# A small memset on GpSimd behind each indirect gather of the first three graph layers

## The chip, the cores and the metric

The kernel runs on one core of one Trainium2 chip. The metric is the device time of one execution in microseconds (us). The engines are called as the profile calls them: PE is TensorE (PEld its weight load), DVE is VectorE, ACT is ScalarE, POOL is GpSimd, SP is SyncE.

## What is computed

A graph of 6250 nodes with 128 features and 106,250 edges (src to dst), sorted by dst. Three graph convolutions follow each other (layers 0, 1, 2 below), then one message-passing step (layer 3):

```
msg_sum = segment_sum(x[src], dst, N)            # layers 0, 1, 2
agg = msg_sum / maximum(deg, 1)[:, None]
out = agg @ W_l.T + b_l + x @ W_r.T              # relu after 0 and 1; h2 = h2 + h1

msg_in = concatenate([nodes[src], edge_features], axis=1)      # layer 3
messages = silu(msg_in @ mw1 + mb1)
aggregated = segment_sum(messages, dst, N)
updated = silu(concatenate([nodes, aggregated], axis=1) @ uw1 + ub1) @ uw2 + ub2
return nodes + updated
```

In front of the convolutions and of layer 3 stands a layer norm with relu, and each of the two parts is added to its input.

## The kernel before

The edges are cut into tiles of 128 and blocks of three tiles (BT = 3), 277 blocks in all. x[src] is made in two ways. For a first, dense share of the edges, TensorE multiplies the node features by counts of how often each source occurs for each destination: the counts are built in layer 0 (L1111, L1114, from compares of DVE at L1627 and L1622), written to memory, and read back in each layer (L1150 in layer 0, L1142 in layers 1 and 2 after a cast at L560). For the rest, the rows are gathered: POOL issues one indirect DMA per tile (L844), which takes 128 row numbers from `src_sb` and brings 128 rows of `table[l]` into `gath`. TensorE then sums the three tiles of a block into at most 31 destinations with a one-hot matrix made by DVE at L1572 (`sum_block`, matmuls at L1095 and L1099 in layer 0, L1092 in the other layers). DVE adds the result to `acc` (L1582).

Layer 0 gathers 117 blocks (351 gathers of 768 bytes a row), layers 1 and 2 gather 77 blocks each (231 gathers of 512 bytes a row), and layer 3 gathers 253 blocks (759 gathers); its other 24 blocks are fetched by TensorE from on-chip rows.

The order on each engine is written out by hand. TensorE interleaves blocks with dense steps by ticks (`ticks`, `block_tick`), each block at a fixed place among the dense steps; since an engine takes its instructions in order, a block whose rows have not landed holds all that stands behind it. POOL's program in a layer is only the gathers, one after the other. `gath` holds seven blocks (LAPS = 7); before block n POOL waits in L840 until TensorE has summed block n-7 (semaphore `block_summed`), and TensorE waits in `sum_block` for `gathered[place]`. `apart(pool)` is an increment of a semaphore that nobody waits for. The first gather of a layer can start only when the table of the layer is written (L826), the table needs all results of the layer before, and these need its last block: what a layer loses, the next one starts later.

The POOL part of the change stands in the loop of L832 to L847. Between the layers POOL has a few subtractions and memsets (L778, L786, L794), and a look at the flag `left_flag` (L799), which is zero here, so that the loops over left edges are skipped.

Of the kernel before, what the change touches and what calls it, by code (L numbers as in the profile page):

```python
# [26 lines left out]
BF16 = mybir.dt.bfloat16  # L27
# [7 lines left out]
P = 128  # L35
# [12 lines left out]
BT = 3  # L48
# [49 lines left out]
BLOCKS_BEFORE = [sum(BLOCKS[:l]) for l in range(5)]  # L98
# [63 lines left out]

EARLY = 3
LAPS = 7
FETCH_EVERY, FETCH_FROM, COPY_AFTER, FETCH_LAG = 11, 4, 12, 16
NFETCH = (NB - 1 - FETCH_FROM - FETCH_LAG) // FETCH_EVERY + 1
FETCHED = [FETCH_FROM + FETCH_LAG + FETCH_EVERY * k for k in range(NFETCH)]
# [73 lines left out]
def slot(l, n):  # L241

    g = BLOCKS_BEFORE[l] + (n if l < 3 else GATHERED.index(n))
    return g % LAPS, g // LAPS


def after(eng, sem, value):

    if value > 0:
        eng.wait_ge(sem, value)  # L250
# [13 lines left out]
def gnn_kernel(nc, x, src_t, src_row, dst_t, dst_first, tile_first, edge_T, WlT, bl, WrT, mw1, mb1, uw1, ub1, uw2, ub2, out):  # L264
    with ExitStack() as ctx:
        def sb(name, shape, dt=F32):
            return ctx.enter_context(nc.sbuf_tensor(name, shape, dt))

        def sem(name):
            return ctx.enter_context(nc.semaphore(name))  # L270
# [12 lines left out]
        def place(size):  # L283

            placed.append(placed[-1] + -(-size // 32) * 32)
            return placed[-2]

        region_at = place(2 * (PIECES + PAIRS + LOWS + DEGS))
        parts_at = place(2 * NTILE * 3 * D)
        gath_at = place(2 * LAPS * BT * 3 * D)  # L290
        key_at, low_at, group_rel_at, place_row_at = place(4 * NC), place(2 * NC), place(2 * R0 * RG * GT), place(4 * (NC // BT))
# [6 lines left out]
        def over(name, shape, dt, at):  # L298

            return nc.alloc_sbuf_tensor_at(name, shape, dt, offset=at)  # L300
# [37 lines left out]

        gath_all = over("gath", [P, LAPS * BT * 3 * D], BF16, gath_at)
        gath_parts = gath_all[:, :].rearrange("p (t m) -> p t m", t=LAPS * BT)  # L340
        gath = gath_all[:, 0:LAPS * BT * 2 * D].bitcast(F32).rearrange("p (t d) -> p t d", t=LAPS * BT)
        onehot = sb("onehot", [P, HOTS, BT, W])
# [15 lines left out]

        tail_at = gath_at + 4 * LAPS * BT * D
        unit_at = units_at + [key_at, key_at + UNIT, tail_at, tail_at + UNIT]  # L360
# [69 lines left out]
        flag_ready = sem("flag_ready")  # L430
        gathered = [sem(f"gathered{s}") for s in range(LAPS)]
        onehot_ready = sem("onehot_ready")
        block_summed = sem("block_summed")
        added = sem("added")
        lowhot_ready = sem("lowhot_ready")
# [43 lines left out]
        def cols(c, n):  # L479
            return slice(c * CH, c * CH + n * P)  # L480
# [20 lines left out]
        def new_rows(c, q, n):  # L501

            return (rows if c % ROWS < 2 else xin)[:, c % 2, 0:n]
# [242 lines left out]
        @block.gpsimd  # L746
        def _(pool):
            nc.gpsimd.memset(ident[:, :], 0.0).then_inc(const_built, 1)
            nc.gpsimd.memset(ones, 1.0).then_inc(const_built, 1)
            nc.gpsimd.memset(ones_h[:, :], 1.0)  # L750
            nc.gpsimd.memset(eps_col[:, :], EPS).then_inc(const_built, 1)
            nc.gpsimd.iota(iota_i, pattern=[[1, KS]], base=0, channel_multiplier=0).then_inc(const_built, 1)
            pool.wait_ge(const_built, 4)
            nc.gpsimd.affine_select(out=ident[:, :], in_=ident[:, :], compare_op=ALU.not_equal, fill=1.0, base=0,
                                    pattern=[[-1, P]], channel_multiplier=1).then_inc(const_built, 1)

            def first_rest(s, of, to):

                def stage(c, q, n):
                    pool.wait_ge(s["part0_ready"], c + 1)  # L760
                    after(pool, s["parts_ready"], c - 1)
                    after(pool, s["part1_ready"], c - 1)
                    nc.gpsimd.tensor_tensor(to[:, q, 0:n], of(c, q, n), parts[:, c * JC:c * JC + n, 0, :], ALU.subtract).then_inc(s["rest_ready"], 1)
                return stage

            def third_part(s, of):

                def stage(c, q, n):
                    pool.wait_ge(s["part1_ready"], c + 1)
                    nc.gpsimd.tensor_tensor(parts[:, c * JC:c * JC + n, 2, :], of[:, q, 0:n], parts[:, c * JC:c * JC + n, 1, :],  # L770
                                            ALU.subtract).then_inc(s["parts_ready"], 1)
                return stage

            def low_half(s):

                def stage(c, q, n):
                    pool.wait_ge(s["high_ready"], c + 1)
                    nc.gpsimd.tensor_tensor(halves[:, c * JC:c * JC + n, 1, :], new_rows(c, q, n), hn[:, q, 0:n], ALU.subtract).then_inc(s["half1_ready"], 1)  # L778
                return stage

            def zero(s):

                def stage(c, q, n):
                    pool.wait_ge(s["z_mm"], c + 1)
                    end = NA if c == NCH - 1 else (c + 1) * CH
                    nc.gpsimd.memset(acc[:, 0, c * CH:end], 0.0).then_inc(acc_zeroed, 1)  # L786
                return stage

            def at_least_one(c, q, n):

                if c == 0:
                    pool.wait_ge(st[1]["sums_done"], 1)
                to = acc[:, 1, cols(c, n)]
                nc.gpsimd.tensor_scalar(to, to, 1.0, None, ALU.max).then_inc(st[1]["degree_ready"], 1)  # L794

            def left_edges(l):

                pool.wait_ge(flag_ready, 1)
                n_left = pool.value_load(left_flag[0:1, 0:1], min_val=0, max_val=EP)  # L799
                with pool.If(n_left > 0):  # L800
                    s = lf[l]
                    with pool.Fori(0, NT) as t:
                        pool.wait_ge(s["idx"], 16 * t + 16)
                        apart(pool)
                        pool.indirect_dma_start(
                            out=gath_left if l > 0 else gath_left_parts, out_offset=None, in_=table[l],
                            in_offset=bass.IndirectOffsetOnAxis(ap=idx_left[:, 0:1].bitcast(U32), axis=0),
                        ).then_inc(s["gathered"], 16)

            nc.gpsimd.memset(shared[:, :].bitcast(F32), 0.0).then_inc(starts_ready, 1)  # L810
            nc.gpsimd.memset(acc[:, 0, :], 0.0).then_inc(acc_zeroed, NCH)
            pool.wait_ge(edges_in, 64)
            for l in range(4):
                if l == 0:
                    staggered((1, third_part(st[0], rest_rows)), (0, first_rest(st[0], kept_rows, rest_rows)))
                    pool.wait_ge(st[0]["parts_ready"], NCH)
                    pool.wait_ge(st[0]["turned"], NCH)
                    nc.gpsimd.memset(acc[:, 1, :], 0.0).then_inc(degree_zeroed, 1)
                elif l == 1:
                    for c in range(DIRECT):  # L820
                        at_least_one(c, c % 2, JC)
                    staggered((3, low_half(st[1])), (0, zero(st[1])))
                elif l == 2:
                    staggered((3, low_half(st[2])), (0, zero(st[2])))

                for q, done in enumerate(table_in[l]):  # L826
                    pool.wait_ge(done, written(l, q))
                if l > 1:
                    left_edges(l)
                if l == 3:  # L830
                    nc.gpsimd.iota(source_col_i[:, :], pattern=[[P, NTILE]], base=0, channel_multiplier=1).then_inc(const_built, 1)
                for n in range(BLOCKS[l]) if l < 3 else GATHERED:  # L832
                    place, _ = slot(l, n)

                    if l == 3:
                        ordinal = GATHERED.index(n)
                        if ordinal >= LAPS:
                            pool.wait_ge(pre_ready, GATHERED[ordinal - LAPS] + 1)
                    else:
                        after(pool, block_summed, BLOCKS_BEFORE[l] + n - LAPS + 1)  # L840
                    apart(pool)
                    for j in range(BT):
                        t = BT * (FIRST[l] + n) + j
                        pool.indirect_dma_start(  # L844
                            out=(gath if l > 0 else gath_parts)[:, BT * place + j, :], out_offset=None, in_=table[l],
                            in_offset=bass.IndirectOffsetOnAxis(ap=src_sb[:, t:t + 1].bitcast(U32), axis=0),
                        ).then_inc(gathered[place], 16)  # L847
                if l < 2:
                    left_edges(l)

# [1072 lines left out]
```

## Time and profile before

| | |
|---|---|
| median of 3 executions | 2369.03 us (2367.98 to 2372.13) |
| the profiled execution's own time | 2367.98 us |
| its span, first to last instruction | 2366.2 us |
| PE busy | 2075.7 us (88%) |
| POOL busy | 1655.9 us (70%), of it 1555.3 in the 1572 gathers |
| DVE busy | 1468.7 us (62%) |
| ACT busy | 1136.4 us (48%) |
| mean granted clock of PE | 0.947 of full speed |

A gather's busy time on POOL is the time in which its descriptors are made, not that in which rows move. The rows move later, and TensorE waits for their landing. "Issue" as a releaser means that an engine stood idle while the profile shows nothing it waited for. Averages over the span mix the four layers, which have different limits; a stretch of one layer tells more.

### The profile page before, as it was taken

The page shows a single profiled execution, that of the slowest core. Times are in us where ns is not written, and L with a number is a line of the kernel's source. Part 1 is how long each engine was busy: PE and PEld are TensorE (multiplying, and loading weights), DVE is VectorE, ACT ScalarE, POOL GpSimd, SP SyncE. Part 2 cuts the span into 40 slices and gives each one's busy share as a digit, 9 for nine tenths or more (in the row PEclk, how much of TensorE's full clock was granted, in tenths as well). Part 3 has the DMA queues.
Part 4 walks back from the last instruction along what each step waited for, and adds up shares of the span by engine and source line. Part 5 has one row for each costly group of instructions (what it writes and reads, how often), then busy time and mean ns, then how long its engine had stood idle before and what let it go on. Part 6 is the DMA issues. An engine that isn't in the chain of part 4 may idle for free.

```text
span 2366.2 us, 44471 instructions
## 1 busy us (share of the span) xinstructions
PE 2075.7 (88%) x13062; PEld 1633.0 (69%) x13062; DVE 1468.7 (62%) x4334; ACT 1136.4 (48%) x2077; POOL 1655.9 (70%) x1666
## 2 busy tenths in 40 slices
PE   1489999999799999899999879899989889999987
PEld 0235555444378777487777658889988888888876
DVE  8878778877533333634444457667676667676764
ACT  4777777766487777687677532111111111111111
POOL 4477777777377777577766157777777777777775
PEclk9689999999899999999999979999999999999997
DMA  4389999898588778487787544434444444444432
GB/s 124 113 284 310 294 307 308 298 298 284 184 249 278 249 246 257 121 285 245 229 250 236 167 139 121 116 109 123 123 113 118 114 123 113 114 119 117 119 108 54
DMA packets 270042, 447.23 MB, mean 189 GB/s; under 512 B 34148, under 2 KB 219815, under 8 KB 263143
## 3 DMA queue, kind: packets, MB, share of 16 engines
q1 hardware_dynamic: 206680, 267.00, 37.0%
q0 software_dynamic: 55920, 114.62, 16.8%
q10 hardware_dynamic: 7200, 62.72, 6.7%
q8 instruction: 109, 1.79, 0.3%
q14 instruction: 133, 1.09, 0.1%
HBM read 363.79 MB, written 80.42 MB: 188 GB/s over the span
## 4 chain that ended last, share of the span: by engine, by line
POOL 36%; PE 33%; issue 14%; DVE 9%; DMA 3%; ACT 2%; DVEq 1%; POOLq 0%; ACTq 0%
POOL gath L844 35%; PE bank L1142 13%; PE bank L1150 6%; PE bank L1092 4%; PE bank L1111 3%; DMA gath<-table,src_sb 3%; PE bank L1192 2%; DVE region L1627 1%; PE bank L1177 1%; PE bank L1095 1%; PE bank L1114 1%; PE bank L1212 1%; ACT shared L967 1%; PE bank L1239 1%; PE bank L1161 1%
## 5 line engine op out<-in xcount | busy, mean ns | idle before, releaser
L844 POOL DMA_INDIRECT gath<-table,src_sb x1572 | 1555.3, 989 | 499.4 <-issue 457.7
L1142 PE MATMUL bank<-unit,halves 128*128 128x500 f32 x1960 | 509.3, 407 | 17.6 <-ACT unit L560 12.5
L560 ACT CAST unit<-region 128x500 fp32r<-128x500 f16 x840 | 453.7, 606 | 106.3 <-PE bank L1142 103.2
L1030 ACT ACTIVATE msg<-msg 128x384 f32<-128x384 f32 x277 | 145.2, 524 | 733.9 <-DVE msg L1670 679.2
L1192 PE MATMUL bank<-source_hot,last_halves 128*128 128x384 f32 x2352 | 494.8, 356 | 0.0
L930 ACT CAST shared<-bank 128x490 f32 x600 | 373.8, 623 | 142.7 <-PE bank L1114 108.5
L1142 PEld LDWEIGHTS bank<-unit,halves 128*128 128x128 f32 x1960 | 362.0, 193 | 92.6 <-ACT unit L560 21.8
L1698 DVE TENSOR_SCALAR source_hot<-source_f,source_col 128x384 fp32r<-128x384 f32 x1176 | 422.6, 422 | 2.1 <-PE bank L1192 1.4
L1192 PEld LDWEIGHTS bank<-source_hot,last_halves 128*128 128x128 f32 x2352 | 414.5, 196 | 3.8 <-issue 2.9
L1582 DVE TENSOR_TENSOR acc<-acc,bank 128x31 f32 (+1 forms) x548 | 105.3, 192 | 371.3 <-PE bank L1092 254.1
L1150 PE MATMUL bank<-region,parts 128*128 128x500 f16 x1176 | 318.1, 378 | 10.1 <-DVE dense_sum L1593 10.1
L1092 PEld LDWEIGHTS bank<-onehot,msg 128*128 128x128 f32 x1662 | 231.3, 201 | 135.9 <-ACT msg L1030 129.3
L1092 PE MATMUL bank<-onehot,msg 128*128 128x31 f32 x1662 | 230.2, 276 | 95.4 <-ACT msg L1030 83.5
L1670 DVE TENSOR_TENSOR msg<-bank,gath 128x384 f32<-128x384 f32 x253 | 140.5, 555 | 245.9 <-issue 166.4
L1177 PE MATMUL bank<-mw,region 128*128 128x128 f32 x1518 | 242.5, 299 | 0.9 <-DVE shared L1745 0.9
L1111 PE MATMUL bank<-region 128*128 128x490 bf16 x600 | 220.2, 395 | 20.6 <-DVE region L1627 13.0
L1627 DVE TENSOR_SCALAR region<-iota_h,key 128x540 bf16<-128x540 f16 x600 | 216.0, 395 | 28.2 <-PE bank L1114 25.3
L1177 PEld LDWEIGHTS bank<-mw,region 128*128 128x128 f32 x1518 | 203.0, 203 | 7.0 <-issue 7.0
L1150 PEld LDWEIGHTS bank<-region,parts 128*128 128x128 bf16 x1176 | 90.9, 100 | 90.9 <-issue 13.0
L1092 PEld LDWEIGHTS bank<-onehot,gath 128*128 128x128 f32 x924 | 124.4, 191 | 38.4 <-issue 29.2
L1572 DVE TENSOR_TENSOR onehot<-iota_f,rel 128x93 f32<-128x93 f32 x548 | 136.5, 251 | 0.3 <-issue 0.2
L1111 PEld LDWEIGHTS bank<-region 128*128 128x128 bf16 x600 | 59.2, 99 | 106.1 <-DVE region L1627 27.7
(164 smaller groups left out, 1686.6 us busy)
## 6 DMA issues: line engine op xcount, KB each, us to landing
region<-counts SPq DMA_DIRECT2D x196, 875.0 KB
counts<-shared ACTq DMA_DIRECT2D x50, 1225.0 KB
region<-in_edge_T SPq DMA_DIRECT2D x138, 384.0 KB
gath<-table,src_sb POOLq DMA_INDIRECT x1572
table<-shared SPq DMA_DIRECT2D x36, 256.0 KB, 2.3
table<-parts SPq DMA_DIRECT2D x12, 384.0 KB, 2.6
source_row<-in_src_row SPq DMA_DIRECT2D x24, 192.0 KB, 3.7
acc<-in_x SPq DMA_DIRECT2D x12, 256.0 KB, 5.1
```

The lines of the kernel that those rows point to most:

```text
L560: copy(units[h][:, :].rearrange("p (b n) -> p b n", b=RG), ring[:, q, :, h * G:(h + 1) * G]).then_inc(done, 1)
L844: pool.indirect_dma_start(out=(gath if l > 0 else gath_parts)[:, BT * place + j, :], out_offset=None, in_=table[l], in_offset=bass.Indirec ...
L930: counted = nc.scalar.copy(stage[:, g % 2, :, bass.ds(at, CW)], count_bank(t))
L1030: nc.scalar.activation(msg[:, n % NMSG], msg[:, n % NMSG], ACT.Silu).then_inc(msg_ready, 1)
L1092: mm = nc.tensor.matmul(summed_in(l, n)[:, 0:W], of, onehot[:, n % HOTS, j, :], start=(j == 0), stop=(j == BT - 1))
L1111: mm = nc.tensor.matmul(count_bank(t), low_of(t), pairhot[:, t % NPAIR, 0:KW].rearrange("p (h w) -> p h w", h=NTILE), start=True, stop=(t ...
L1142: mm = nc.tensor.matmul(sum_bank(ordinal), halves[:, hi, a, :], units[h][:, :], start=(hi == 0 and a == 0), stop=(hi == NTILE - 1 and a == 1))
L1150: mm = nc.tensor.matmul(sum_bank(ordinal)[:, 0:g * G].rearrange("p (b n) -> p b n", b=g), parts[:, hi, a, :], ring[:, q, 0:g, h * G:(h + 1 ...
L1177: mm = nc.tensor.matmul(edge_bank(n)[:, j * D:(j + 1) * D], efT[:, h % NEF, t * P:(t + 1) * P], mw[:, 1, :], start=True, stop=True)
L1192: mm = nc.tensor.matmul(bank[7][:, 0:BT * P], last_halves[:, h, a, :], source_hot[:, y % NHOT, :], start=(h == 0 and a == 0), stop=False)
L1627: nc.vector.tensor_scalar(pairhot[:, t % NPAIR, :], iota_h[:, :], key[:, t:t + 1], None, ALU.is_equal).then_inc(pairhot_ready, 1)
L1698: nc.vector.tensor_scalar(source_hot[:, y % NHOT, :], source_f[:, k % 2], source_col[:, h:h + 1], None, ALU.is_equal).then_inc(source_hot_ ...
```

## The change

After each gather of layers 0, 1 and 2, POOL now fills a tile of its own, 128 partitions by 128 bf16 elements, with zeros. Nothing reads that tile. Each memset counts up a new semaphore, and each waits for it to have reached the number of memsets before it.

```
+EARLY_REST = 128
...
+        early_rest = sb("early_rest", [P, EARLY_REST], BF16)
+        early_rested = sem("early_rested")
...
                         ).then_inc(gathered[place], 16)
+                        if l < 3:
+                            after(pool, early_rested, BT * (BLOCKS_BEFORE[l] + n) + j)
+                            nc.gpsimd.memset(early_rest[:, :], 0.0).then_inc(early_rested, 1)
```

`after(eng, sem, value)` is a wait for at least that value, and nothing for the value 0. POOL's order before, from the last memset of layer 0's preparation through the gathers of layer 0 to the work of the layer behind them:

```order
L770 TENSOR_TENSOR parts<-gath,parts 128x128
L818 MEMSET acc 128x6372
L844 DMA gath<-table,src_sb 128x384 x351
L799 TENSOR_LOAD left_flag
L799 ISA x2
L800 COMPARE_AND_BRANCH
```

and POOL's order of the changed kernel from the same place (its lines are numbered 3 higher):

```order
L773 TENSOR_TENSOR parts<-gath,parts 128x128
L821 MEMSET acc 128x6372
L847 DMA gath<-table,src_sb 128x384
L853 MEMSET early_rest 128x128
L847 DMA gath<-table,src_sb 128x384
L853 MEMSET early_rest 128x128
L847 DMA gath<-table,src_sb 128x384
```

A memset stands behind each of the 351 gathers, and in the same way behind each of the 231 of layer 1 and of layer 2, 813 in all. The 759 gathers of layer 3 stand as before, and the instructions of the other engines keep their order.

## Rows read from the trace of the kernel before

**Rows 1.** The page of the kernel before: the chain that ended last, by engine.

```profile
POOL 36%; PE 33%; issue 14%; DVE 9%; DMA 3%; ACT 2%; DVEq 1%; POOLq 0%; ACTq 0%
```

**Rows 2.** Busy time by stretch: layers 0, 1 and 3.

```profile
core 0: us, PE busy (x) PEld busy (x) DVE busy (x) ACT busy (x) POOL busy (x), PEclk, DMA share, GB/s
115.00:612.00 497.00, 463.89 (x3802) 237.15 (x3802) 385.66 (x1105) 351.40 (x564) 372.48 (x352) 0.97 0.88 293
...
662.00:957.00 295.00, 278.25 (x1413) 232.08 (x1413) 92.15 (x306) 221.82 (x410) 218.83 (x231) 0.98 0.83 259
...
1377.00:2366.00 989.00, 889.42 (x5792) 837.65 (x5791) 667.29 (x2059) 189.03 (x366) 743.71 (x759) 0.94 0.41 115
```

**Rows 3.** POOL gathers, layers 0, 1, 2: busy, mean ns; idle, releasers.

```profile
L844 POOL DMA_INDIRECT gath<-table,src_sb x351 | 372.0, 1060 | 107.3 <-issue 98.3 <-PE bank L1099 9.1
...
L844 POOL DMA_INDIRECT gath<-table,src_sb x231 | 218.8, 947 | 71.5 <-issue 66.7 <-PE bank L1092 3.4 <-DMA table<-shared 1.4
...
L844 POOL DMA_INDIRECT gath<-table,src_sb x231 | 220.7, 956 | 89.0 <-issue 64.1 <-PE bank L1092 24.9
```

**Rows 4.** Timeline of POOL: start, duration; ends of layer 1 and within layer 2.

```profile
950.12 0.94 POOL L844 DMA_INDIRECT gath<-table,src_sb  x1 [0.30 <-issue]
...
1113.48 1.01 POOL L844 DMA_INDIRECT gath<-table,src_sb  x1 [0.30 <-issue]
```

**Rows 5.** Timeline of TensorE: blocks at three places in layers 1 and 2.

```profile
956.80 0.75 PE L1092 MATMUL bank<-onehot,gath 128*128 128x31 f32 x6
...
1126.51 0.75 PE L1092 MATMUL bank<-onehot,gath 128*128 128x31 f32 x6
...
1337.75 0.75 PE L1092 MATMUL bank<-onehot,gath 128*128 128x31 f32 x6
```

**Rows 6.** Chain in time: start, duration (DMA: issue to landing; POOLq: sequencer).

```profile
578.80 1.23 POOLq L799
...
585.59 7.50 DMA gath<-table,src_sb
...
935.14 6.33 DMA gath<-table,src_sb
```

**Rows 7.** Gathers (L844) in three stretches: min/median/max ns, first and last start.

```profile
L844 POOL DMA_INDIRECT gath<-table,src_sb x351: 942/947/2777, 115.7 to 593.6; - x176
...
L844 POOL DMA_INDIRECT gath<-table,src_sb x12: 942/952/1394, 579.1 to 593.6; - x12
...
L844 POOL DMA_INDIRECT gath<-table,src_sb x88: 940/944/1425, 1004.9 to 1114.8; - x88
```

**Rows 8.** The block matmuls of L1099 in layer 0, the same view.

```profile
L1099 PE MATMUL bank<-onehot,ones_h x351: 176/177/188, 145.3 to 600.6; 128*128 128x31 bf16 x176
```

**Rows 9.** Timeline of POOL at the end of layer 0.

```profile
586.85 1.39 POOL L844 DMA_INDIRECT gath<-table,src_sb  x1 [0.30 <-issue]
...
593.65 1.15 POOL L844 DMA_INDIRECT gath<-table,src_sb  x1 [0.30 <-issue]
```

**Rows 10.** Timeline of POOL at the start of the kernel and of layer 0.

```profile
0.75 0.20 POOL L748 MEMSET ident<- 128x128 f32 x1 [0.29 <-POOLq L1917]
...
1.04 0.20 POOL L750 MEMSET ones_h<- 128x128 bf16 x1
1.18 0.09 POOL L751 MEMSET eps_col<- 128x1 f32 x1
...
2.06 0.29 POOL L754 TENSOR_SCALAR_AFFINE_SELECT ident<-ident 128x128 f32<-128x128 f32 x1 [0.17 <-POOL region L752]
...
110.04 5.45 POOL L818 MEMSET acc<- 128x6372 f32 x1
115.66 1.23 POOL L844 DMA_INDIRECT gath<-table,src_sb  x1 [0.17 <-issue]
```

**Rows 11.** VectorE's groups by form, in layers 0 and 1.

```profile
L1627 DVE TENSOR_SCALAR region<-iota_h,key 128x540 bf16<-128x540 f16 x561 | 197.0, 387 | 25.1 <-PE bank L1114 22.7 <-DVE acc L1612 0.2
...
L560 DVE CAST unit<-region 128x500 fp32r<-128x500 f16 x67 | 45.0, 671 | 25.0 <-PE bank L1142 24.2
```

## The prediction

> **What bounds the kernel now.** I read the chain that ended last first: POOL has 36% of it, TensorE 33%, and "issue" another 14% [rows 1]. So I cut the span at the layers [rows 2]. In the three that the change touches, 351, 231 and 231 gathers are issued [rows 3]. The table shows TensorE busy 464 of 497 us in layer 0 and 278 of 295 in layer 1: nearly full, so a second question is needed, who would be late if POOL took a little more.
>
> POOL's pace answers it. In layer 1 a gather takes 0.947 us in the mean [rows 3], and in front of it lie 0.30 us of "issue" [rows 4]: one every 1.25 us. 231 times 1.25 is 289 us: the time from the first gather at 662.1 to the last one's end at 951.1. POOL never rests in this layer; its waits for TensorE are 3.4 us in all [rows 3]. At the end the margin is thin: the last gather ends at 951.06, its block's matmuls start at 956.80 [rows 4, 5], 5.7 us later, and the chain shows a gather's landing at 6.33 us, 22 us before that [rows 6].
>
> Layer 0 is the same with a longer start. The first gather starts at 115.7, the last one at 593.6 [rows 7]; 477.9 us over 350 steps is 1.365 us a gather. Mean duration is 1.060 us, against a median of 0.947 [rows 3, 7]: some gathers are stretched. POOL waits 9.1 us for TensorE. The 117 blocks of TensorE (351 matmuls of L1099, three each) run from 145.3 to 600.6 [rows 8], 3.92 us a block, while POOL needs 4.10 (three times 1.365): POOL starts far ahead and has lost its lead by the end. Its last gather ends at 594.8 (593.65 + 1.15), the last block's last matmul starts at 600.6, and the chain shows a landing of 7.50 us just before [rows 6, 8, 9]. There is no spare time left here.
>
> Layer 2 is different: POOL waits 24.9 us for TensorE [rows 3], because other work lies between the blocks.
>
> **What the change adds.** After each of 351 + 231 + 231 = 813 gathers, POOL gets one memset of 128x128 bf16 and a wait for the memset before. Nothing is removed, and no other engine's order changes. Nobody but POOL waits for the new semaphore.
>
> *The memset's own time.* The trace has the same shape once: L750, 0.20 us long, but in a queue: three memsets of this width start at 0.75 (then one that is left out) and 1.04, and what follows starts at 1.18. Three steps in 0.43 us are 0.143 us each; I use 0.145 [rows 10]. Between two gathers lie 0.30 us, between a memset and a gather 0.17 us (110.04 + 5.45 to 115.66) [rows 10]. No row shows a memset behind a gather. The cheapest reading is that it fits in the 0.30 us: 0 added. The dearest is that a gather keeps its 0.30 us behind it, and then come 0.20 us of memset and 0.17 us to the next gather: 0.37 us added. I take 0.145 us, the pace at which memsets follow each other: the 0.30 us in front of a gather look like its own preparation (0.17 us of it show behind a memset), which then simply begins later.
>
> *The wait.* Memset k waits for memset k-1, which is a whole gather older (at least 0.94 us). Where POOL waits for its own previous result the trace has 0.17 us of reaction (L754) [rows 10], which the gather between covers: cost 0. Behind the waiting memset stands only the next gather. POOL's queue today reads far ahead: it is at the load of L799 at 578.80 [rows 6], with 12 gathers still to start [rows 7]; now it reads one gather ahead, and one is enough as long as reading an instruction takes less than a gather's 0.94 us. If that cover were gone, the price is at most another 0.17 us per gather, which is within the bound of 0.37.
>
> *The neighbour in layer 0.* Here VectorE runs 561 compares of L1627, 128x540 in 387 ns, 197 us of the 485 us window (41%). In layer 1 its copy of 128x500 takes 671 ns [rows 11], so L1627 runs in a faster mode. Layer 0 is also where gathers are stretched, by 1.060 - 0.947 = 0.113 us in the mean. A memset that arrives during such a compare (41%) and waits for half of it (0.19 us) costs 0.08 us more. Bounds: 0, and the whole 0.39 us every time.
>
> The row shows stretched gathers only beside fast compares; the Trainium skill (SBUF — State Buffer, Who interferes with whom) has the rule for it: VectorE in a 2-port mode and a GpSimd operation exclude each other for the whole instruction, and the second to come blocks fully. It speaks against my small 0.08: if it held for every memset, the dear end would apply. The trace agrees with the direction (1.060 beside 0.947 us) and not with a block on every operation, since the median gather of layer 0 is as short as layer 1's.
>
> *The sum, layer by layer.* Layer 0: 351 x (0.145 + 0.08) = 79 us, all of it on the path, since POOL is late there already. Layer 1: 231 x 0.145 = 33.5 us, less about 2 us of margin at its end (5.7 us against landings that I put at about 4 us when fewer share the queues) = 31.5 us. Layer 2: what counts is the block with the smallest margin early on, before TensorE falls behind. The 29th block's last gather, the 87th, ends at 1114.49 and its matmuls start at 1126.51 [rows 4, 5, 7], a margin of 12.0 us, of which 5 are landing (estimate from the 6.33 us of rows 6 and the 5.7 us above). 87 x 0.145 = 12.6 us, less 7 = 5.6 us late. The remaining memsets are paid out of the 24.9 us that POOL waits there. Layer 3 has no memset and only starts later. Together 79 + 31.5 + 5.6 = 116 us.
>
> The profiled execution took 2367.98 us (span 2366.2), the median is 2369.03, 1 us more, which I neglect: 2367.98 + 116 = **2484 us**. TensorE's clock is not in the sum: it was granted 0.97 and 0.98 in layers 0 and 1 [rows 2]. TensorE will wait more there (464 us of work in 576 us), and a somewhat lower clock would still be hidden behind POOL.
>
> **Rivals.**
> 1. *Serial handling.* Every memset costs 0.37 us. Layer 0: 130 us; layer 1: 85.5 - 2 = 83.5; layer 2: POOL alone would need 231 x (1.25 + 0.37) = 374 us from 1004.9, and with 5 us of landing it ends 46 us behind the last block's 1337.75 [rows 5]. 260 us: 2628 us. For it: the 0.17 us behind L818. Against it: memsets themselves follow at 0.145 us.
> 2. *The memset is locked out in layer 0 by a whole compare each time.* 351 x (0.145 + 0.387) = 187 us, with 31.5 and 5.6: 224 us, 2592 us. For it: stretched gathers. Against it: the median gather is not stretched. This is the Trainium skill's port rule of above at its strongest.
> 3. *Not slower: the memset disappears in the 0.30 us between gathers.* Place: POOL between two gathers. If that idle time is a hand-over in which the engine can work, nothing is added: 2368 to 2372 us. It decides below 0.008 us a gather, as 582 gathers of layers 0 and 1 times 0.008 is 4.7 us, 0.2% of the time, about what a measurement of this kernel tells from no change. For it: "issue" is idle time by the profile. Against it: it is 0.30 us in front of gathers of any length [rows 4, 9], as work of a fixed size would be.
> 4. *Faster.* The spacing keeps gathers away from compares, and their stretch (351 x 0.113 = 40 us) goes while the memsets are hidden: 2330 us. Both must be true together.
>
> **How the numbers follow.** Forecast 0.76, with its own range 2426 to 2545 (0.10 us a gather without disturbance: 35 + 21 + 2 = 58 us; 0.20 us with 0.13 more in layer 0: 116 + 44 + 12 = 172 us, and 5 for the rest). Serial 0.08, locked out 0.07, hidden 0.07, faster 0.02. The range 2426 to 2600 takes in the forecast and the second rival and leaves the others out. Slower 0.91, same 0.07, faster 0.02.
>
> **What would show it.** In the changed profile a group of 813 memsets on POOL, about 0.2 us each, most of its idle time "issue". Starts of consecutive gathers in layer 1 at 1.39 to 1.40 us, not 1.25 (hidden) and not 1.62 (serial). In layer 0 about 1.59 us in the mean; 1.9 would be the lock. Layer 1 gets 31 to 34 us longer, layer 2 under 10, layer 3 keeps its 989 us. TensorE waits for gathers in layers 0 and 1, most of its new idle time. The forecast fails if pitch in layer 1 does not move, if TensorE's idle time is spent elsewhere than in L1092 and L1095, or if layer 3's length moves by more than 10 us.

## The result and the profile after

The changed kernel takes 2424.09 us (median of 4 runs, 2419.51 to 2429.55), the kernel before 2368.51 us beside it: a ratio of 1.0236, 95% interval 1.0209 to 1.0264. The change makes the kernel slower by 50 to 63 us, 55.6 us between the two medians. The direction and the place were as forecast, the size was half: 2484 us was said, and 2424 lies 2 us below the range.

The profiled execution took 2415.55 us, less than the other four of the changed kernel, with a span of 2413.6, 47.4 us more than before. The page of the changed kernel, its busy times and the chain by engine:

```profile
span 2413.6 us, 45284 instructions
## 1 busy us (share of the span) xinstructions
PE 2083.5 (86%) x13062; PEld 1628.3 (67%) x13062; DVE 1477.5 (61%) x4334; ACT 1136.1 (47%) x2077; POOL 1845.1 (76%) x2479
...
POOL 61%; issue 15%; PE 13%; DVE 6%; ACT 2%; DMA 2%; DVEq 0%; POOLq 0%; ACTq 0%; SPq 0%
```

TensorE executes the same 13062 matmuls (busy 2083.5 us, before 2075.7); the chain now runs through POOL for 61% instead of 36% [rows 1]. POOL by layer, in the view of [rows 3] (x number of instructions | busy us, mean ns | idle us, releasers):

```profile
L847 POOL DMA_INDIRECT gath<-table,src_sb x351 | 370.3, 1055 | 57.7 <-issue 57.5 <-PE bank L1105 0.2
L853 POOL MEMSET early_rest<- 128x128 bf16 x351 | 84.0, 239 | 0.1
...
L847 POOL DMA_INDIRECT gath<-table,src_sb x231 | 220.1, 953 | 38.7 <-issue 38.2 <-PE bank L1098 0.5
L853 POOL MEMSET early_rest<- 128x128 bf16 x231 | 51.0, 221 | 0.1
...
L847 POOL DMA_INDIRECT gath<-table,src_sb x231 | 222.7, 964 | 39.6 <-issue 38.6 <-PE bank L1098 1.0
L853 POOL MEMSET early_rest<- 128x128 bf16 x231 | 51.0, 221 | 0.1
```

The three pairs are layers 0, 1 and 2. Add busy and idle time of each, and compare with [rows 3]. Layer 0: 370.3 + 84.0 + 57.7 = 512.0 us against 372.0 + 107.3 = 479.3, 32.7 us more. Layer 1: 309.8 against 290.3, 19.5 us more. Layer 2: 313.3 against 309.7, 3.6 us more, and the idle time that ended with TensorE went from 24.9 to 1.0 us there. Not all of the 24.9 was waiting, since each such gap holds the usual 0.305 us as well: 89.0 us of idle time less 231 times 0.305 leaves 18.5 us of real waits, and most of the memsets was paid from them. By the same working layer 0 had none: 107.3 us is 351 times 0.305. Note the idle time: in layer 1 it fell from 71.5 to 38.7 us. The memsets took 51.0 us of POOL, but 32.8 us of that were idle before.

How the loss reaches TensorE is in its waits, changed kernel, layers 0 and 1 (us in total, times, longest):

```profile
PE bank L1101 <- DMA gath<-table,src_sb: 32.4, 23, 5.1
...
PE bank L1098 <- DMA gath<-table,src_sb: 27.3, 31, 2.4
```

and the same two lines of the kernel before:

```profile
PE bank L1095 <- DMA gath<-table,src_sb: 6.7, 7, 2.2
...
PE bank L1092 <- DMA gath<-table,src_sb: 16.6, 24, 2.1
```

TensorE waits for gathers 32.4 instead of 6.7 us in layer 0 and 27.3 instead of 16.6 in layer 1. These waits are most of its new idle time, but not of all the time lost. From a layer's first gather to the next layer's, TensorE's idle time grew by 20.6 us in layer 0 (49.0 to 69.6) and by 12.7 in layer 1 (26.2 to 38.9). Its busy time grew too, by 7.4 and 6.3 us, for the same matmuls, with the granted clock at 0.96 and 0.97 instead of 0.97 and 0.98 [rows 2]. The first gathers of layers 1, 2 and 3, and with them all that follows, start later by steps. After:

```profile
L847 POOL DMA_INDIRECT gath<-table,src_sb x231: 950/951/1045, 690.2 to 997.7; - x116
...
L847 POOL DMA_INDIRECT gath<-table,src_sb x231: 950/951/1425, 1052.0 to 1362.1; - x116
...
L847 POOL DMA_INDIRECT gath<-table,src_sb x759: 940/947/1706, 1420.8 to 2398.0; - x190
```

and before:

```profile
L844 POOL DMA_INDIRECT gath<-table,src_sb x231: 940/944/1045, 662.1 to 950.1; - x116
...
L844 POOL DMA_INDIRECT gath<-table,src_sb x231: 938/944/1436, 1004.9 to 1313.1; - x116
...
L844 POOL DMA_INDIRECT gath<-table,src_sb x759: 940/946/1376, 1377.1 to 2350.9; - x190
```

Layer 1 starts 28.1 us later (690.2 against 662.1), layer 2 47.1, layer 3 43.7, and the span ends 47.4 later. Layers 0 and 1 have all of it. The 3.4 us that layer 2 is shorter and the 3.7 that layer 3 is longer are not more than traces differ in layers with no memset: layer 2 takes 372.2 us in the kernel before and 366.6 in the kernel below that has memsets in layer 0 alone.

Between two gathers, the changed kernel looks like this in layer 1 (start, duration, idle before):

```profile
799.88 0.95 POOL L847 DMA_INDIRECT gath<-table,src_sb  x1 [0.17 <-issue]
800.83 0.22 POOL L853 MEMSET early_rest<- 128x128 bf16 x1
801.21 0.95 POOL L847 DMA_INDIRECT gath<-table,src_sb  x1 [0.17 <-issue]
```

The memset starts at the gather's end (799.88 + 0.95 = 800.83), with no gap, and the next gather 0.17 us after the memset. Over the 231 gathers of layer 1 the median distance of two starts is 1.335 us, against 1.249 before: 0.086 us per gather, not 0.145.

### The profile page after: what moved, and what is told of

It is laid out like the page before. It is cut to its first block, busy times and chain, and to the rows that moved or that the text cites. A ratio compares the mean times of both kernels' runs of the same rounds, so it can differ in the third digit from the quotient of the medians.

```text
span 2413.6 us, 45284 instructions
## 1 busy us (share of the span) xinstructions
PE 2083.5 (86%) x13062; PEld 1628.3 (67%) x13062; DVE 1477.5 (61%) x4334; ACT 1136.1 (47%) x2077; POOL 1845.1 (76%) x2479
## 4 chain that ended last, share of the span: by engine, by line
POOL 61%; issue 15%; PE 13%; DVE 6%; ACT 2%; DMA 2%; DVEq 0%; POOLq 0%; ACTq 0%; SPq 0%
POOL gath L847 55%; PE bank L1148 7%; POOL early_rest L853 6%; PE bank L1098 2%; DMA gath<-table,src_sb 1%; DMA table<-shared 1%; PE bank L1356 0%; ACT shared L973 0%; DVE acc L1867 0%; PE bank L1218 0%; PE bank L1357 0%; ACT unit L563 0%; DVE iota_f L1374 0%; PE bank L1219 0%; PE bank L1156 0%
## 5 line engine op out<-in xcount | busy, mean ns | idle before, releaser
L1098 PEld LDWEIGHTS bank<-onehot,msg 128*128 128x128 f32 x1662 | 229.5, 200 | 145.2 <-ACT msg L1036 139.0
L1098 PE MATMUL bank<-onehot,msg 128*128 128x31 f32 x1662 | 229.5, 275 | 103.7 <-ACT msg L1036 94.1
L1633 DVE TENSOR_SCALAR region<-iota_h,key 128x540 bf16<-128x540 f16 x600 | 225.0, 409 | 35.0 <-PE bank L1120 32.2
L853 POOL MEMSET early_rest<- 128x128 bf16 x813 | 186.1, 229 | 0.4
L1098 PEld LDWEIGHTS bank<-onehot,gath 128*128 128x128 f32 x924 | 123.7, 192 | 55.7 <-issue 47.7
L1098 PE MATMUL bank<-onehot,gath 128*128 128x31 f32 x924 | 118.9, 265 | 28.9 <-DMA gath<-table,src_sb 28.4
```

Of the source, the lines that this page charges most:

```text
L853: nc.gpsimd.memset(early_rest[:, :], 0.0).then_inc(early_rested, 1)
L1098: mm = nc.tensor.matmul(summed_in(l, n)[:, 0:W], of, onehot[:, n % HOTS, j, :], start=(j == 0), stop=(j == BT - 1))
L1633: nc.vector.tensor_scalar(pairhot[:, t % NPAIR, :], iota_h[:, :], key[:, t:t + 1], None, ALU.is_equal).then_inc(pairhot_ready, 1)
```

## The experiments

Each kernel is the changed one with the edit shown, if nothing else is said. "Distance" is the median time from one gather's start to the next in layer 1, worked out from all 231 of them in the trace.

### One layer at a time

```
-                        if l < 3:
+                        if l == 0:          # then l == 1, then l == 2
```

Layer 0 alone:

> The memset of 128 columns stands behind the 351 gathers of layer 0 alone. If the loss is POOL's pace in the layers where POOL is late, layer 0 gets 351 x 0.09 = 31 us longer (ratio about 1.013) and layers 1 to 3 keep their lengths. Rival: the layers share the loss through something common (clock, memory), and each pays a third, about 16 us.

Measured: 2396.41 us, ratio 1.0135 (1.0114 to 1.0157), +32 us. In its trace the time from layer 0's first gather to layer 1's is 574.7 us against 546.5, 28.2 more. Layers 1 and 3 keep theirs (342.1 and 989.0 against 342.8 and 989.1).

Layer 1 alone:

> The memset stands behind the 231 gathers of layer 1 alone. POOL's pace: 231 x 0.086 = 20 us, less up to 2 us of margin at the layer's end: +18 to +20 us, ratio about 1.008. Rival: something common, about 16 us in each layer.

Measured: 2386.04 us, ratio 1.0086 (1.0062 to 1.0109), +20 us by the ratio. In its trace layer 1 takes 360.1 us against 342.8, and layers 0, 2 and 3 stay within 1.5 us of the kernel before.

Layer 2 alone:

> The memset stands behind the 231 gathers of layer 2 alone. POOL waits for TensorE there, and the tightest block has a margin of 7 us against 87 x 0.086 = 7.5 us: under 2 us, ratio 1.000 to 1.002, and POOL's waits for TensorE in the layer (24.9 us before) shrink by some 20 us. Rival: something common, about 16 us.

Measured: 2368.91 us, ratio 1.0011 (0.9990 to 1.0032), no difference that can be told. POOL's group in the layer:

```profile
L847 POOL DMA_INDIRECT gath<-table,src_sb x231 | 222.5, 963 | 41.0 <-issue 39.4 <-PE bank L1098 1.6
L853 POOL MEMSET early_rest<- 128x128 bf16 x231 | 51.0, 221 | 0.1
```

Its waits for TensorE (L1098 here) fell from 24.9 us to 1.6. The three losses add up to 2.3%, the whole change's 2.36%: the layers are independent, and the two in which POOL is late have all of it that can be told from nothing. The rival of a shared cause falls.

### The wait without the memset

The kernels from here on ask what the 0.086 us a gather are made of. Theory A: of the 0.30 us between two gathers 0.14 us exist only between two gathers and a memset can run in them, while 0.165 us stand in front of every gather. Theory B: an instruction of another kind between two gathers costs 0.086 us, whatever its size.

```
-                            nc.gpsimd.memset(early_rest[:, :], 0.0).then_inc(early_rested, 1)
+                            pool.sem_inc(early_rested, 1)
```

> No memset: the wait stays, and POOL's own increment of the semaphore takes the memset's place. If the wait or the semaphore have a part in the loss, gathers of layer 1 start more than 1.25 us apart; if the memset has all of it (both theories), 1.249 us apart and the time of the kernel before within 0.2%.

Measured: 2365.1 us, ratio 0.9999 (0.9989 to 1.0009), distance 1.252 us. The wait and the increment cost nothing, as the prediction had it. Here the wait is for an increment of POOL's queue; a wait for a memset, one gather old, costs nothing either in the kernel with one column below (distance 1.249 us).

```profile
800.58 0.95 POOL L847 DMA_INDIRECT gath<-table,src_sb  x1 [0.30 <-POOLq L853]
801.83 0.95 POOL L847 DMA_INDIRECT gath<-table,src_sb  x1 [0.30 <-POOLq L853]
```

The idle time in front of a gather is still 0.30 us; the profile now puts it down to POOL's own queue.

### The memset's length

```
-EARLY_REST = 128
+EARLY_REST = 8           # then 256, then 48
```

> The memset writes 8 columns instead of 128. Theory A (the 0.30 us between two gathers are 0.14 us that exist only between two gathers, during which a memset can already run, and 0.165 us in front of every gather; a gather then costs 0.95 + length of the memset + 0.165 us): the memset takes about 0.12 us, gathers of layer 1 start 1.23 to 1.24 us apart (before 1.249, with 128 columns 1.335), time within 10 us of the kernel before, rather faster. Theory B (an instruction of another kind between two gathers costs 0.086 us whatever its size): 1.335 us apart, 45 to 55 us slower than before.

Measured: 2368.16 us, ratio 1.0014 (1.0001 to 1.0028), distance 1.255 us.

> The memset writes 256 columns. Theory A: 0.107 us longer than with 128 (0.84 us for each 1000 columns, from the lengths of 512 and 6372 columns in the profile before), so gathers of layer 1 start 1.44 us apart; layers 0 and 1 get 582 x 0.193 = 112 us longer than before, layer 2 some 10 us: ratio about 1.05. Theory B: 1.335 us apart and about +2.4% as with 128.

Measured: 2485.89 us, ratio 1.0511 (1.0494 to 1.0529), distance 1.441 us.

One column, and behind the gathers of layer 3 too (`if True:` in place of `if l < 3:`, and the number of the block among the gathered ones):

> A memset of one column behind every gather of all four layers. Theory A: one column takes about 0.10 us, so gathers start 0.95 + 0.10 + 0.165 = 1.21 to 1.22 us apart, 0.03 to 0.04 us less than before; layers 0, 1 and 3 (1341 gathers) gain up to 45 us, where TensorE can follow, probably half of that: ratio 0.98 to 0.995. Theory B: 1.335 us apart in all layers, 582 + 759 gathers x 0.086 = 115 us slower at most.

Measured: 2366.11 us, ratio 1.0005 (0.9994 to 1.0016), distance 1.249 us in layer 1. Theory A had promised a gain here; there is none.

> A memset of 48 columns in layers 0 to 2. Theory (the fixed part of one memset is hidden between two gathers, the columns are not, 0.83 ns each): gathers of layer 1 start 1.249 + 0.040 = 1.28 to 1.29 us apart. Rival (everything up to some length is hidden, as 8 columns were nearly): 1.25 to 1.26 us apart.

Measured: distance 1.269 us (a single execution, 2367.3 us beside 2359.02 of the kernel before). It is between the two expectations: both were off.

Two memsets of 128 columns:

```
+                            nc.gpsimd.memset(early_rest2[:, :], 0.0).then_inc(early_rested, 1)
```

> Two memsets of 128 columns, into two tiles, behind every gather of layers 0 to 2. Theory: the 0.30 us between two gathers hide the fixed part of one instruction, so that the first memset costs 0.086 us, while the second costs the full 0.145 us at which memsets follow each other at the start of the kernel: gathers of layer 1 start 1.335 + 0.145 = 1.48 us apart. Rival: only columns count, 256 in two pieces as in one: 1.44 us apart.

Measured: 2520.73 us (2 executions), ratio 1.0655 (1.063 to 1.0679), distance 1.475 us. The same view of POOL for these kernels, first one column:

```profile
799.57 0.94 POOL L847 DMA_INDIRECT gath<-table,src_sb  x1 [0.19 <-issue]
800.52 0.12 POOL L853 MEMSET early_rest<- 128x1 bf16 x1
800.82 0.95 POOL L847 DMA_INDIRECT gath<-table,src_sb  x1 [0.19 <-issue]
```

48 columns:

```profile
801.16 0.95 POOL L847 DMA_INDIRECT gath<-table,src_sb  x1 [0.16 <-issue]
802.11 0.15 POOL L853 MEMSET early_rest<- 128x48 bf16 x1
802.42 0.95 POOL L847 DMA_INDIRECT gath<-table,src_sb  x1 [0.16 <-issue]
```

256 columns:

```profile
801.19 0.33 POOL L853 MEMSET early_rest<- 128x256 bf16 x1
801.68 0.95 POOL L847 DMA_INDIRECT gath<-table,src_sb  x1 [0.17 <-issue]
```

two of 128 columns:

```profile
800.07 0.22 POOL L854 MEMSET early_rest<- 128x128 bf16 x1
800.22 0.22 POOL L855 MEMSET early_rest<- 128x128 bf16 x1
800.60 0.95 POOL L848 DMA_INDIRECT gath<-table,src_sb  x1 [0.16 <-issue]
```

Read the time from a gather's end to the next start. It is 0.30 us with nothing between [rows 4], and still 0.31 with a memset of 0.12 us (800.51 to 800.82). With 48 columns it is 0.31 to 0.32, the memset 0.155 and then 0.16. With 128 it is 0.39 (0.22 + 0.17), with 256 0.49 (0.33 + 0.17), with two memsets 0.53 (0.15 to the second one's start, 0.22, 0.16). One rule fits all six kernels with memsets: the time from a gather's end to the next one's start is the larger of 0.305 us and (time from the first memset's start to the last one's end + 0.165 us). The medians over layer 1 are 0.305 us (1 and 8 columns), 0.316 (48), 0.384 (128), 0.491 (256) and 0.525 (two of 128). The rest of each distance is the gather itself, 0.944 us in the median before and 0.950 to 0.953 with memsets of 8 columns or more; why it is longer by 0.006 us is open. Theory A was right on the long memsets and lacked the floor, which is why one column wins nothing; theory B (a fixed price) falls, as the price goes from 0 to 0.192 us with the columns. The second of two memsets costs 0.14 us, the pace of [rows 10] on which the prediction had put the first one.

### The compares of layer 0

The last expected term was 0.08 us more in layer 0, from memsets that fast compares lock out. In the changed kernel the memset is 239 ns long in layer 0 and 221 in layer 1, 0.018 us more. VectorE's compare grew too. Before it took 387 ns [rows 11]; after, and with 256 columns, from 115 to 590 us:

```profile
L1633 DVE TENSOR_SCALAR region<-iota_h,key 128x540 bf16<-128x540 f16 x519 | 190.5, 402 | 27.3 <-PE bank L1120 25.1
```

```profile
L1633 DVE TENSOR_SCALAR region<-iota_h,key 128x540 bf16<-128x540 f16 x491 | 195.5, 434 | 29.4 <-PE bank L1120 27.0
```

402 and 434 ns. So each of the two holds up the other. With 128 columns the shares are alike: 561 compares times 15 ns are 8 us for VectorE, 351 memsets times 18 ns are 6 us for POOL. With 256 columns the compares grow by 47 ns and the memsets still by 19. The 8 us of VectorE do not reach TensorE, whose waits for these compares in layer 0 go from 6.1 to 6.7 us. The 6 us of POOL come from the 131 memsets (37%) that start while a compare runs: 0.269 us in the mean, all others 0.222. The 116 longest of these 131 end 0.135 to 0.139 us after the compare does, and so they waited for its end. To see what the pair does without the fast mode, the compare was written as an operation with two operands in SBUF, in the kernel before and in the changed one:

```
-nc.vector.tensor_scalar(pairhot[:, t % NPAIR, :], iota_h[:, :], key[:, t:t + 1], None, ALU.is_equal)
+nc.vector.tensor_tensor(pairhot[:, t % NPAIR, :], iota_h[:, :], key[:, t:t + 1].to_broadcast([P, KS]), ALU.is_equal)
```

> The kernel before, with the compare of layer 0 written as a tensor-tensor operation (key broadcast as second operand), which should run at one element a cycle, 0.65 to 0.75 us instead of 0.387, so layer 0 gets 100 to 200 us longer by VectorE alone. Theory (gathers of layer 0 are stretched by the fast compares): their mean length falls from 1.060 us to 0.95 to 0.97. Rival (they are stretched by the crowded transfers of the layer): it stays above 1.03.

> The changed kernel with the same slow compare. Theory (memset and fast compare exclude each other, and of the pair the compare mostly waits: 0.387 us alone, 0.402 with 128 columns, 0.434 with 256): the slow compare has the same length with and without memsets, within 0.005 us, and the memset of layer 0 falls from 0.239 us to the 0.221 of layer 1. Rival (the memset slows any neighbour): the slow compare is 0.015 us longer than in the run without memsets.

Measured, one execution each: 2519.47 us without memsets and 2574.02 with them, beside 2359.02 of the kernel before. Layer 0, first gather to first gather, grew from 546.5 to 695.8 us without memsets. VectorE (from 115 to 590 us) and POOL in layer 0, without memsets:

```profile
L1627 DVE TENSOR_TENSOR region<-iota_h,key 128x540 bf16<-128x540 f16 x419 | 280.7, 712 | 13.9 <-PE bank L1114 13.3
...
L844 POOL DMA_INDIRECT gath<-table,src_sb x351 | 523.2, 1491 | 106.8 <-issue 104.1 <-PE bank L1099 2.7
```

with memsets:

```profile
L1633 DVE TENSOR_TENSOR region<-iota_h,key 128x540 bf16<-128x540 f16 x397 | 266.6, 714 | 18.4 <-PE bank L1120 17.4
...
L847 POOL DMA_INDIRECT gath<-table,src_sb x351 | 527.4, 1502 | 58.0 <-issue 57.5 <-PE bank L1105 0.5
L853 POOL MEMSET early_rest<- 128x128 bf16 x351 | 77.5, 221 | 0.2
```

For the memset the theory held: 221 ns, as in layer 1, and the compare has 712 and 714 ns with and without memsets. For the gathers it fell, and the other way round than any theory had it: their mean went up, from 1060 to 1491 ns (a single gather of 29.8 us has 0.08 us of that; the median is 964). The 600 compares now have two operands in SBUF and are nearly twice as long. The Trainium skill (SBUF — State Buffer, Who interferes with whom) says that such an operation contends with a GpSimd instruction that reads SBUF, not with one that only writes. The trace agrees on both: the gather, which reads its row numbers from `src_sb`, goes to 1.49 us, the memset beside the same compares stays at 0.221.

With that the trace of before was read again, by what VectorE runs when a gather of layer 0 starts. 72 gathers start with VectorE idle and take 0.945 us in the mean; 121 start during a fast compare (L1627), 0.986 us; 70 during L1622, 1.253 us; 43 during L1635, 1.194 us. Both of these have two SBUF operands, and they are also the longest of the three (0.957 and 0.674 us, against 0.387). The excess over 0.946 us in the four groups is 0, 5, 21 and 11 us, of 40 us in all: about four fifths of the stretch are not from the compares that the prediction blamed. Two gathers of it (starts and durations of POOL and DVE):

```profile
258.14 0.63 DVE L1627 TENSOR_SCALAR region<-iota_h,key 128x540 bf16<-128x540 f16 x2
258.16 0.95 POOL L844 DMA_INDIRECT gath<-table,src_sb  x1 [0.30 <-issue]
...
305.74 0.96 DVE L1622 TENSOR_TENSOR region<-iota_h,low 128x768 bf16<-128x768 f16 x1 [0.52 <-PE bank L1114]
...
306.12 1.40 POOL L844 DMA_INDIRECT gath<-table,src_sb  x1 [0.30 <-PE bank L1099]
```

The first starts together with a fast compare and takes 0.95 us, the second starts beside L1622 and takes 1.40. It ends at 307.52, 0.82 us after L1622 (306.70).

That 0.82 us is the same for nearly all of them. Of the 149 gathers of layer 0 that take 0.965 us or more, 144 end 0.811 to 0.835 us after the end of an instruction of VectorE. Take the gathers beside which one instruction of VectorE runs from 0.06 us before the gather's start to 0.15 us behind it. With L1622 they are 56 and take 1.292 us in the mean, with L1635 36 and 1.241, with the fast compare 56 and 1.054. With the one-operand cast of L560 in layers 1 and 2, 0.67 us long and not fast, they are 60, and none of them is stretched (0.944 us). So a gather waits for the end of an operation with two SBUF operands, and for that of a fast compare in the same way; the first kind costs more in this kernel because its operations are longer. What a long operation with one operand in a fast mode would cost, no run shows.

The last kernel tries to make use of it. In the kernel before, L1622 is split:

```
-                    nc.vector.tensor_tensor(lowhot[:, b % 2], among, of, ALU.is_equal).then_inc(lowhot_ready, 1)
+                    for j in range(LB):
+                        m = nc.vector.tensor_scalar(lowhot[:, b % 2, j, :], iota_h[:, 0:P], low[:, b * LB + j:b * LB + j + 1], None,
+                                                    ALU.is_equal)
+                    m.then_inc(lowhot_ready, 1)
```

(`low` is kept in float32 for it.)

> The kernel before, with the compare of L1622 (two SBUF operands, 957 ns, beside which 83% of the gathers that start are stretched, 21 us in all) written as six tensor-scalar compares of 128 columns against a float32 column. Theory (operations of VectorE with two SBUF operands stretch the gathers, fast ones little): the mean gather of layer 0 falls from 1.060 to about 1.00 us, POOL needs some 20 us less for the layer, and the kernel gains what TensorE can follow, 3 to 15 us (ratio 0.994 to 0.999), if VectorE is not busier (six compares of about 0.15 us are 0.9 us). Rival (the fast compares stretch them as much): the mean gather stays at 1.05 to 1.07 us, the time within 0.2%, or slower by VectorE's extra instructions.

Measured: 2362.17 us, ratio 0.9985 (0.9969 to 1.0001), 5 rounds. POOL and the new compares in layer 0:

```profile
L844 POOL DMA_INDIRECT gath<-table,src_sb x351 | 362.7, 1033 | 109.2 <-issue 96.1 <-PE bank L1099 13.0
...
L1621 DVE TENSOR_SCALAR region<-iota_h,low 128x128 bf16<-128x128 f16 x551 | 107.1, 304 | 13.2 <-PE bank L1114 12.4
```

The mean gather fell to 1033 ns, half of what was expected. VectorE spends 107.1 us on the six-fold compare, where L1622 took 87. Busy and idle time of POOL in the layer is 471.9 instead of 479.3 us, so the direction is right, but the whole kernel's gain is at the edge of what can be measured. The trace shows both why half of the stretch stayed and why the other half gave nothing. The fast compares stretch gathers as well: the 72 gathers that start beside the new L1621 take 1.098 us in the mean, and those beside the old fast compare (L1628 here) 1.013 instead of 0.986. Together they have 19 of the 31 us of stretch that are left; L1635, which was not changed (L1636 here), has 11. And TensorE now waits for no gather in layer 0, yet its last block starts at 600.7 us (before 600.5), though the last gather ends at 586.8 instead of 594.8. The time from layer 0's first gather to layer 1's is 546.5 us in both. So POOL is late enough that any addition shows, but taking time from it alone wins nothing there.

## Why the prediction was wrong, point by point

- *POOL bounds layers 0 and 1, has room in layer 2, and layer 3 only shifts.* Right: +32, +20 and no measurable loss from the single layers, and 989.1 us before against 992.8 after from layer 3's first gather to the end. "All of it on the path" was a little too much for layer 0: POOL's last gather ends 31.4 us later, layer 1 starts 28.1 later, as the last block now starts 4.0 us after the end of its last gather instead of 5.7, and what lies between it and layer 1 is 1.6 us shorter.
- *The memset's own time, 0.145 us.* Wrong, and the step that weighs most in layer 1: measured 0.086. The 0.30 us in front of a gather were taken as fixed preparation that "simply begins later". In fact 0.14 us of them exist only behind another gather, and a memset runs in them. All numbers stood in the rows: 0.20 (length) + 0.17 (behind a memset) - 0.30 (replaced) = 0.07 us [rows 10]. The two bounds used the same rows with the memset counted as all hidden or the gap as not shortened at all; the reading between, in which the idle time changes its length with its neighbour, was not priced. 351 and 231 times 0.059 us too much are 21 and 14 us.
- *The neighbour in layer 0, 0.08 us.* Wrong, 28 us of the 79 forecast: the distance grew there by 0.090 us in the mean (1.366 to 1.456), hardly more than the 0.086 of layer 1. The share of memsets that meet a compare was right (37%, forecast 41%), but each of them waits 0.048 us and not half a compare, 0.19: 0.018 us in the mean, 6 us in all. Part of the waiting falls on VectorE instead, which is not the bound. The gathers of layer 0 also got 0.005 us shorter in the mean, where those of layer 1 got 0.005 longer; why is not shown. And the evidence for the term was misread: four fifths of the stretch of layer 0's gathers come from operations with two SBUF operands, which [rows 11] did not show.
- *The wait, 0.* Right (0.9999).
- *Layer 2, 5.6 us.* With 0.086 us the sum of the prediction gives 87 x 0.086 - 7 = 0.5 us; measured nothing that can be told.
- *Margins.* 351 x 0.090 + 231 x 0.086 - 2 + 0.5 = 50 us, beside 47.6 in the profiled executions and 50 to 63 in the interval. With the measured prices the sum comes to the interval's lower end, and so the fault is one of size in two terms. It is not exact by layer: 32 us for layer 0, where the trace has 28, and 18 for layer 1, where it has 19.
- *The rivals.* Serial handling (2628 us) and the full lock-out (2592 us) both fell: the distance is 1.335 us and not 1.62 in layer 1, and 1.456 and not 1.9 in layer 0. The hidden memset is true for one column and nearly for 8, and false for the 128 of the change.
- *The range* took its lower end, 2426 us, from 0.10 us a gather. It should have reached down to the 0.07 that the rows gave. (At its upper end layer 2 is 87 x 0.20 - 7 = 10 us, not 12, which changes nothing.)

## What to carry to other kernels

Idle time in front of an instruction is not a constant of that instruction: before adding work into a gap, ask how long the gap is behind the new neighbour, and price the change as new length plus new gap minus old gap. On the engine that sets the pace, even 0.086 us counts when it comes 582 times; on one that waits (layer 2) the same instruction is free. When an operation is stretched, look which instruction of the neighbour runs at its start before naming the culprit, as the most frequent neighbour need not be it. And before shortening the engine that is late, look how much of it the next engine can follow: in layer 0, 8 us less on POOL gave nothing.

## What the runs showed of the hardware that was not expected

- Between two indirect gathers of 128 rows POOL needs 0.305 us, or the time from the start of the memsets between them to their end plus 0.165 us, whichever is more. Distances from start to start: 1.249 (none, or 1 column), 1.255 (8), 1.269 (48), 1.335 (128), 1.441 (256), 1.475 us (two of 128).
- A memset and a fast compare of VectorE hold each other up: the compare takes 387, 402, 434 ns with 0, 128 and 256 columns, and the memset of 128 columns grew by 18 ns. A memset that has to wait ends 0.137 us after the compare.
- A gather that starts while VectorE runs an operation with two SBUF operands, or a fast compare, ends about 0.82 us after that operation's end (144 of the 149 stretched gathers of layer 0). It takes 0.945 us beside an idle VectorE and 0.944 beside a cast with one operand, 1.25 beside L1622, and 1.49 in the mean when the 600 compares had two SBUF operands, while a memset keeps its 0.221 us beside the same compares.
